# Weight preparation and modulation moved into the programs of the two main phases

## What was changed

The modulation's instructions move into the head of the decay attention's program, in scratch of its tiles; its constant loads are counted by two semaphores, and only the sum `hob` on GpSimd and the output projection on TensorE wait for the second (`ld_late`). The weight preparation moves into the node chain's program, in scratch of its tiles. VectorE does it behind the first input's norm, TensorE ahead of its first transposes. The inputs' norms are called one at a time, ahead of each of the first four time steps, on every engine that has a part in them, the queue of SyncE with the input loads included.

```diff
 def decay_attention_phase(...)
-        N_CONST = 16 * (3 + 7 + 2 + 8 + 6 + 12 + 1 + 1)
+        N_CONST = 16 * (3 + 7 + 6 + 8 + 1)
+        N_LATE = 16 * (2 + 8 + 4 + 1)
...
         def _(sync):
+            sync.dma_start(cT, a["c"].rearrange("b d -> d b"), allow_slow_non_contiguous=True).then_inc(mod_loaded, 16)
+            sync.dma_start(wmod, a["wmod"]).then_inc(mod_loaded, 16)
             loads = [
...
             for p in range(2):
                 sync.sem_inc(x_stored[p], 16)
+            sync.wait_ge(mod_steps, 11)
+            sync.dma_start(mod_rows, mod.rearrange("b k n -> b (k n)")).then_inc(mod_stored, 16)
+            sync.wait_ge(mod_stored, 16)
...
             def s_hob(it, p):
+                gp.wait_ge(ld_late, N_LATE)
...
-            gp.wait_ge(ld_const, N_CONST)
             run(gp, ...
...
+            ve.wait_ge(mod_exp, 1)
+            ve.tensor_scalar(one_ex, ex, 1.0, None, ALU.add).then_inc(mod_steps, 1)
...
             ve.wait_ge(ld_const, N_CONST)
...
-            vector_loads(ac)
+            column_loads(ac)
+            ac.wait_ge(mod_loaded, 32)
+            ac.activation(ex, cT, ACT.Exp, scale=-1.0).then_inc(mod_exp, 1)
+            value_loads(ac)
+            late_loads(ac)
             ac.wait_ge(ld_const, N_CONST)
...
             def s_oproj(it, p):
+                pe.wait_ge(ld_late, N_LATE)
 def node_chain_phase(...)
         def run(eng, inputs, time):
-            for n in range(LANES):
-                inputs(0, n)
             for t in range(-3, 2):
+                if t < LANES - 3:
+                    inputs(0, t + 3)
                 time(0, t, lambda s: s >= 0)
...
         def _(sync):
...
             for c in counts:
                 c.start(sync)
+            for c, (edges, _) in enumerate(WIRING):
+                weight_load(sync, edge[:, 0, c, :], a["We"][edges[1]])
+                weight_load(sync, edge[:, 1, c, :], a["We"][edges[2]])
+            weight_load(sync, wo, a["Wo"].rearrange("c m n -> m c n"))
...
             def input_norm(it, n):
                 input_stats(it, n)
                 input_sums(it, n)
                 input_shift(it, n)
+                if n == 0:
+                    prepare_weights()
...
         def _(pe):
             pe.wait_ge(loaded, N_CONST)
             pe.wait_ge(filled, 2)
             pe.wait_ge(ones_ready, 1)
+            pe.wait_ge(w_loaded, W_ALL)
...
+            pe.wait_ge(WV.sem[0], WV.at("bo", 0))
             free = [None]
...
-    modulation_phase(nc, a, mod_rows)
     decay_attention_phase(nc, a, mod_rows, x_mid)
...
-        chain_weights(nc, a, w)
         node_chain_phase(nc, a, w, mod_rows, x_mid, out)
```

More of the change, by code:

```diff
@@ L100, in start @@
             eng.sem_inc(sem, 1 + lane * len(self.names))
[L103 to L162, removed]
@@ L238, in bank @@
             return ps[:, 4 * p + n, :]
+        scratch = hidden[1][:].rearrange("p m t -> p (m t)")
+        wmod, mod = scratch[:, 0:6 * D], scratch[0:B, 6 * D:12 * D].rearrange("b (k n) -> b k n", k=6)
+        cT, ex, one_ex, silu = (scratch[:, 12 * D + B * i:12 * D + B * (i + 1)] for i in range(4))
+        sign, size = (qm[1][0:B, i, 0:2 * D].rearrange("b (k n) -> b k n", k=2) for i in range(2))
+        gates = mod[:, 2::3, :]
+        mod_loaded, mod_exp, mod_steps, mod_summed, mod_stored = (ctx.enter_context(nc.semaphore("a_" + n)) for n in
+                                                                  ("mod_loaded", "mod_exp", "mod_steps", "mod_summed", "mod_stored"))
         def chunked(ap):
@@ L243, in decay_attention_phase @@
         ld_const = ctx.enter_context(nc.semaphore("a_const_loaded"))
+        ld_late = ctx.enter_context(nc.semaphore("a_late_loaded"))
         picks_ready = ctx.enter_context(nc.semaphore("a_picks_ready"))
@@ L315, in at_step, with column_loads, value_loads @@
             return go
-        def vector_loads(eng):
+        def column_loads(eng):
             for i, n in enumerate(("ln1_w", "ln1_b", "ln2_w", "ln2_b", "q_b", "k_b")):
                 eng.dma_start(cols[:, i:i + 1], a[n].rearrange("(p a) -> p a", a=1)).then_inc(ld_const, 16)
+        def value_loads(eng):
             for half in rounds:
@@ L322, in vector_loads @@
                     cs = slice(D // 2 * half, D // 2 * half + D // 2)
-                    hs = slice(LH // 2 * half, LH // 2 * half + LH // 2)
                     into = [t[:, cs].rearrange("p (m r k) -> p m r k", m=LR, r=2)[:, :, block, :] for t in (vw, rows[:, 0, :])]
@@ L327, in vector_loads, with late_loads @@
                                   allow_slow_non_contiguous=True).then_inc(ld_const, 16)
-                    eng.dma_start(blockmask[:, hs, :].rearrange("p (m r) w -> p m r w", m=LR)[:, :, block, :],
-                                  a["c_blockmask"][:, hs, :].rearrange("p (r m) w -> p r m w", m=LR)[:, block], allow_slow_non_contiguous=True).then_inc(ld_const, 16)
-            eng.dma_start(decb[:], a["dec_b"].rearrange("(a n) -> a n", a=1).broadcast_to([P, LH])).then_inc(ld_const, 16)
-            eng.dma_start(f1b[:], a["f1_b"].rearrange("(m p) -> p m", p=P), allow_slow_non_contiguous=True).then_inc(ld_const, 16)
+            eng.dma_start(decb[:], a["dec_b"].rearrange("(a n) -> a n", a=1).broadcast_to([P, LH])).then_inc(ld_const, 16)
+        def late_loads(eng):
+            for n, b in ((1, "o_b"), (2, "f2_b")):
+                eng.dma_start(rows[:, n, :], a[b].rearrange("(a n) -> a n", a=1).broadcast_to([P, D])).then_inc(ld_late, 16)
+            for half in rounds:
+                for block in range(2):
+                    hs = slice(LH // 2 * half, LH // 2 * half + LH // 2)
+                    eng.dma_start(blockmask[:, hs, :].rearrange("p (m r) w -> p m r w", m=LR)[:, :, block, :],
+                                  a["c_blockmask"][:, hs, :].rearrange("p (r m) w -> p r m w", m=LR)[:, block], allow_slow_non_contiguous=True).then_inc(ld_late, 16)
+            eng.dma_start(f1b[:], a["f1_b"].rearrange("(m p) -> p m", p=P), allow_slow_non_contiguous=True).then_inc(ld_late, 16)
+            for half in rounds:
+                for m in blocks:
+                    rows_in = slice(16 * (LR * half + m), 16 * (LR * half + m) + 16)
+                    eng.dma_start(ow[rows_in, :], a["o_w"].rearrange("(s r m k) n -> s m r k n", s=2, r=2, m=LR)[half, m]).then_inc(ld_late, 16)
         @block.sync
         def _(sync):
+            sync.dma_start(cT, a["c"].rearrange("b d -> d b"), allow_slow_non_contiguous=True).then_inc(mod_loaded, 16)
+            sync.dma_start(wmod, a["wmod"]).then_inc(mod_loaded, 16)
             loads = [
@@ L342, in _ @@
                 sync.dma_start(dst[:], src, allow_slow_non_contiguous=True).then_inc(ld_const, 16)
[L343 to L348, removed]
             for steps in (M, V, S, G):
@@ L575, in s_y @@
                 ve.tensor_tensor(hn[p][:], chunked(bank(p, 2)), hob[p][:], ALU.add).then_inc(V.sig(p, "y"), 1)
+            ve.wait_ge(mod_exp, 1)
+            ve.tensor_scalar(one_ex, ex, 1.0, None, ALU.add).then_inc(mod_steps, 1)
+            ve.wait_ge(mod_steps, 1)
+            ve.reciprocal(ex, one_ex).then_inc(mod_steps, 1)
+            ve.wait_ge(mod_steps, 2)
+            ve.tensor_tensor(silu, cT, ex, ALU.mult).then_inc(mod_steps, 1)
+            ve.wait_ge(mod_summed, 1)
+            for k in range(2):
+                ve.tensor_copy(mod[:, 3 * k:3 * k + 3, :].rearrange("b k n -> b (k n)"), bank(0, k)[0:B, 0:3 * D]).then_inc(mod_steps, 1)
+            ve.wait_ge(mod_steps, 5)
+            for k in (1, 4):
+                ve.tensor_scalar(mod[:, k, :], mod[:, k, :], 1.0, None, ALU.add).then_inc(mod_steps, 1)
+            ve.tensor_scalar(sign, gates, 0.0, 2.0, ALU.is_ge, ALU.mult).then_inc(mod_steps, 1)
+            ve.scalar_tensor_tensor(size, gates, -1.0, gates, ALU.mult, ALU.max).then_inc(mod_steps, 1)
+            ve.wait_ge(mod_steps, 9)
+            ve.tensor_scalar(size, size, 0.25, None, ALU.max).then_inc(mod_steps, 1)
+            ve.wait_ge(mod_steps, 10)
+            ve.scalar_tensor_tensor(gates, sign, -1.0, size, ALU.add, ALU.mult).then_inc(mod_steps, 1)
             ve.wait_ge(ld_const, N_CONST)
@@ L808, in s_f2 @@
                 ins.then_inc(M.sig(p, "f2"), 1)
+            pe.wait_ge(mod_steps, 3)
+            for k in range(2):
+                ins = pe.matmul(bank(0, k)[0:B, 0:3 * D], silu, wmod[:, k * 3 * D:(k + 1) * 3 * D], start=True, stop=True)
+            ins.then_inc(mod_summed, 1)
             pe.wait_ge(ld_const, N_CONST)
@@ L834, in at @@
         return it * (self.slots * self.events * self.by) + ((s + self.ahead) * self.events + k + 1) * self.by
[L837 to L869, removed]
-                load(sync, edge[:, 0, c, :], a["We"][edges[1]])
-                load(sync, edge[:, 1, c, :], a["We"][edges[2]])
-            load(sync, wo[:], a["Wo"].rearrange("c m n -> m c n"))
-            M.start(sync)
-            V.start(sync)
-            sync.wait_ge(loaded, ALL)
-        @block.scalar
```

(139 more changed lines are left out.)

## What the kernel has to compute

```python
mod = (silu(c) @ wmod).reshape(16, 6, 1, 128)
sa, ca, ga, sb, cb, gb = (mod[:, i] for i in range(6))
ga = (2 * (ga >= 0) - 1) * max(abs(ga), 0.25)      # gb likewise
h = layernorm(x) * (1 + ca) + sa
x = x + ga * decay_attention(h)                    # LN, q/k/v, decay, out proj, FFN with GELU
h = layernorm(x) * (1 + cb) + sb
for c in range(6):                                 # node chain; nodes[-1] = h
    q = ew[c, 0] * (nodes[in_q] @ We[eq] + be[eq])
    k = ew[c, 1] * (nodes[in_k] @ We[ek] + be[ek])
    v = ew[c, 2] * (nodes[in_v] @ We[ev] + be[ev])
    o = mha(q, k, v, Wq[c], Wk[c], Wv[c], Wo[c])   # 8 heads of 16
    nodes[c] = act_w[c] * o + q
x = x + gb * (layernorm(nodes[5]) * ln_g + ln_b)
```

## Baseline

| what | value |
|---|---|
| median of 3 runs | 3799.9 us (3798.93 to 3812.18) |
| profiled execution, its time and span | 3799.78 us, 3798.0 us |
| TensorE (PE) busy | 3505.4 us, 92% |
| VectorE (DVE) busy | 2880.3 us, 76% |
| ScalarE (ACT) busy | 2720.7 us, 72% |
| GpSimd (POOL) busy | 1429.4 us, 38% |
| chain that ended last | PE 60%, DVE 4%, ACT 3%, issue 3%, POOL 1% |

### One profiled run, no edit

How to read it: one execution, slowest core, us unless ns; L and a number is a source line. 1 busy time by engine, 2 the same in 40 slices (tenths; PEclk the granted TensorE clock), 3 DMA queues, 4 the chain that set the end, 5 groups by cost and what they waited for, 6 DMA issues and landing times.

```text
span 3798.0 us, 76821 instructions
## 1 busy us (share of the span) xinstructions
PE 3505.4 (92%) x22284; PEld 1580.5 (42%) x22284; DVE 2880.3 (76%) x5857; ACT 2720.7 (72%) x4962; POOL 1429.4 (38%) x1236
## 2 busy tenths in 40 slices
PE   3898988989649999999999999999999999999997
PEld 2555555555424333333333333333333333333333
DVE  3656566566337888888788888878888888888884
ACT  1655555555416888888788888878888888888886
POOL 2333333333233333345433334543343444333432
PEclk9999999999857999999899999999999999999999
DMA  1000000000134443443334444443433444434331
GB/s 29 9 17 10 17 12 14 17 10 16 32 49 60 61 68 60 62 73 66 68 61 68 60 62 73 69 69 60 66 61 61 73 74 68 65 60 64 60 61 35
DMA packets 165189, 191.85 MB, mean 51 GB/s; under 512 B 34672, under 2 KB 89200, under 8 KB 164736
## 3 DMA queue, kind: packets, MB, share of 16 engines
q1 hardware_dynamic: 150784, 184.45, 29.6%
q10 hardware_dynamic: 13952, 1.87, 0.3%
HBM read 23.66 MB, written 8.44 MB: 8 GB/s over the span
## 4 chain that ended last, share of the span: by engine, by line
PE 60%; DVE 4%; ACT 3%; issue 3%; POOL 1%; DMA 0%; ACTq 0%; DVEq 0%; SPq 0%; POOLq 0%
PE b_ps L1473 23%; PE b_ps L1502 18%; PE b_ps L1455 5%; PE b_ps L1546 3%; DVE b_mx L1258 3%; PE b_ps L1554 2%; PE b_ps L1540 2%; PE b_ps L1526 2%; PE b_ps L1533 2%; ACT b_nrows L1394 1%; ACT b_prob L1362 1%; PE b_ps L1510 1%; PE b_ps L1487 1%; ACT b_xi L1341 1%; DVE b_nm L1266 0%
## 5 line engine op out<-in xcount | busy, mean ns | idle before, releaser
L1258 DVE TENSOR_REDUCE b_mx<-b_ps 128x1 f32<-128x512 f32 x3072 | 1956.3, 684 | 341.2 <-PE b_ps L1473 316.2
L1362 ACT ACTIVATE b_prob<-b_ps 128x512 f32<-128x512 f32 x3072 | 1661.5, 595 | 310.4 <-PE b_ps L1487 300.9
L1473 PE MATMUL b_ps<-b_kst,b_qst 48*128 48x512 f32 x3072 | 1152.4, 455 | 39.8 <-DVE b_mx L1258 25.7
L1487 PE MATMUL b_ps<-b_qst,b_kst 50*128 50x512 f32 x3072 | 1150.5, 451 | 2.6 <-ACT b_prob L1362 2.6
L1473 PEld LDWEIGHTS b_ps<-b_kst,b_qst 48*128 48x128 f32 x3072 | 474.0, 188 | 910.6 <-DVE b_mx L1258 722.9
L1502 PE MATMUL b_ps<-b_prob,b_vaug 128*32 128x512 f32 x6144 | 829.3, 612 | 0.0
L1169 POOL TENSOR_TENSOR b_qp<-b_qf,b_splitter 128x512 f32<-128x512 f32 x96 | 100.0, 1041 | 1079.8 <-ACT b_qf L1378 1079.8
L1487 PEld LDWEIGHTS b_ps<-b_qst,b_kst 50*128 50x128 f32 x3072 | 476.5, 186 | 20.3 <-ACT b_prob L1362 14.3
L555 DVE TENSOR_TENSOR a_hidden<-a_ps,a_dec 128x512 f32<-128x512 f32 x256 | 174.8, 690 | 237.1 <-PE a_ps L753 136.1
L633 ACT ACTIVATE a_absd<-a_ps 128x512 f32<-128x512 f32 x256 | 152.5, 596 | 225.4 <-PE a_ps L742 203.7
L1502 PEld LDWEIGHTS b_ps<-b_prob,b_vaug 128*32 128x32 f32 x6144 | 121.3, 108 | 270.9 <-issue 178.8
(11 more groups left out here) (215 smaller groups left out, 4748.1 us busy)
## 6 DMA issues: line engine op xcount, KB each, us to landing
b_kst<-b_kp SPq DMA_DIRECT2D x576, 128.0 KB, 4.4
b_qst<-b_qp SPq DMA_DIRECT2D x576, 128.0 KB, 4.3
a_x<-in_x SPq DMA_DIRECT2D x16, 256.0 KB, 3.0
x_mid<-a_xn SPq DMA_DIRECT2D x16, 256.0 KB, 2.3
b_xi<-x_mid SPq DMA_DIRECT2D x16, 256.0 KB, 2.8
b_xo<-x_mid SPq DMA_DIRECT2D x16, 256.0 KB, 2.7
out<-b_hx SPq DMA_DIRECT2D x16, 256.0 KB, 2.3
a_modb<-mod_rows SPq DMA_DIRECT2D x16, 192.0 KB, 3.4
```

What stands on the lines that cost most here:

```text
L1258: ve.tensor_reduce(mx[s % 2][:, k // CH, k % CH:k % CH + 1], s1_bank[(PAIRS * s + k) % SRING], AX.X, ALU.max).then_inc(max_done.sem, 1)
L1362: ac.activation(prob[n % PRING][:, k % 4, :], s2_bank[(PAIRS * s + k) % SRING], ACT.Exp).then_inc(exp_done.sem, 1)
L1473: pe.matmul(s1_bank[(PAIRS * s + k) % SRING], qst[s % RING][rows, h % 4, c * P:(c + 1) * P].bitcast(FP32R), kst[s % RING][rows, h % 4, :]. ...
L1487: pe.matmul(s2_bank[(PAIRS * s + k) % SRING], kst[s % RING][rows, j, c * P:(c + 1) * P].bitcast(FP32R), qst[s % RING][rows, j, :].bitcast( ...
```

## Measured

Change in run time: -0.51%.

The changed kernel takes 3776.6 us (median of 8 runs, 3773.0 to 3789.7) against 3798.2 us before on the same chips: ratio 0.9949, interval 0.9931 to 0.9966, that is 13 to 26 us less. The profiled execution took 3775.5 us.

The account below looks back on a forecast made before the run. TensorE was taken to bound the chain's steady part, untouched by the change, with gains only at two heads where engines wait. Terms 18 + 11 (29 less 18 given back) - 3 = 26 us gave 3774 us, range 3761 to 3788 us.

Parts of the forecast that it names:

- 18 us at the first head: Start of the attention: loads issued beside the modulation, fewer awaited by the first norm, so 18 us less.
- 29 us at the second: Start of the chain: memsets and first input fit into the weight-load wait; first keys near 1072 us, 29 us earlier.
- 18 us given back between time steps: Chain's first time steps: the other three inputs make each step wait about 6 us, 18 us in all, leaving 11 us.
- 3 us for a later rise of TensorE's clock: Chain's ramp: new gaps delay the clock's rise from 0.50, taken as a cost of 3 us.
- The forecast's way to the other side: Ramp: clock stays at 0.50 some 80 us longer, costing 40 us, ending at 3811 us; slower by over 0.5%: chance 0.05.
- the estimate that the awaited loads land near 22 us: Start of the attention: loads the first norm waits for land near 22 us; the last load landed at 40.52 us before.
- That the late loads would be in when GpSimd's sum `hob` asks for them: Attention: loads not awaited by the first norm should have landed when `hob` needs them; no separate size given.

## Afterwards

### Why the prediction was right or wrong

The forecast was 3774 us (3761 to 3788) as a sum: 18 us at the first head, plus 29 us at the second, minus 18 us given back between time steps, minus 3 us for a later rise of TensorE's clock. The kernel took 3776.6 us, 0.51% less than before (0.34 to 0.69%). The direction and the size came out; the terms did not, and three of the four were mis-sized. The closeness of the sum is luck in part: the profiled executions are 24.4 us apart, because the first head and the part given back came out some 4 and 8 us worse than forecast, and the clock and a stretch that no term held some 7 us each better. The forecast's way to the other side, half clock for some 80 us longer, did not come.

**Main cause.** The gain is mostly the first head's, the start of the attention. The attention's loads used to start behind the modulation and were all awaited; now they are issued beside it, and only part of them is awaited. The first norm starts at 28.30 us and not at 42.55 us, 14.3 us earlier. With the modulation folded in alone it started at 28.01 us, and the attention's last store came 15.7 us earlier. With the loads beside the modulation but all of them awaited it started at 35.28 us, so each of the two halves brings 7 us. With the chain's part alone, and the first head as before, the kernel took 3801.3 us (ratio 1.0005, 0.9985 to 1.0025): without the first head's part the gain is gone. The second head, the start of the chain, adds 5.7 us in the trace, counted from the last store to the chain's sixth projection of keys (186.4 against 192.1 us); with the chain's part alone it was 5.9 us. The two profiled executions are 24.4 us apart: 14.3 us up to the first norm, 6.7 us in the rest of the attention, 5.7 us at the second head, and 2.2 us lost again behind the sixth keys. The medians are 21.6 us apart.

**The first head, 18 us forecast, 14.3 us measured.** The step that failed is the estimate that the awaited loads land near 22 us. They were in at 25.85 us, the last of them issued only at 17.59 us, behind ScalarE's other loads. Two waits ended almost together: the inputs' loads too came in only at 28.3 us, because their issue waits until the store of the modulation has landed, and this store of 48 KB took 10.8 us (12.52 to 23.36 us) among the constant loads; in the kernel before, with nothing else under way, the next program's first loads followed its issue by 2.2 us (11.78 to 13.95 us). By the Trainium skill ("DMA: Bandwidth & Descriptors", section "Issuing engines are not separate DMA queues") transfers begun by different engines run on the same 16 DMA engines and interleave. The trace agrees: SyncE's last load ahead of the store, issued at 7.19 us, took 9.2 us to land, and the store still came in only 7 us after that, while ScalarE's queue was issuing its loads. That the late loads would be in when GpSimd's sum `hob` asks for them held: it ran at 37.47 us without a wait.

**The early start of the chain, 29 us forecast, 27.8 us measured** (first keys 41.7 us after the last store, 69.5 us before). This step held.

**What is given back, 18 us forecast, about 26 us measured.** The advantage from the last store shrank from 27.8 us at the first keys to 21.4 at the first scores, 11.7 at the third keys and 2.0 at the fourth. The change puts the norms of the second to fourth input between the first time steps (the interleaving). The forecast named the right mechanism, engines that serve the next input only after the slot before, but took 6 us for each return where the first cost 6.4 us and the second and third 9.7 us. It left one engine out: VectorE begins the input's statistics only behind the last maximum of its queue, so the whole chain of the norm stands bare, with nothing on TensorE beside it. The chain of waits of the changed kernel (start, us, what) at the third input:

```profile
1095.98 0.74 PE b_ps L1438
1096.74 0.46 DVE b_mx L1189
1097.35 0.69 DVE b_mx L1189
1098.46 0.78 DVE b_stats L1153 x4
1100.00 1.03 POOL b_h_root L1054
1101.26 1.66 ACT b_xi L1283 x4
1102.98 1.26 POOL b_xi L1058
1104.32 1.27 POOL b_xi L1060
1105.72 1.09 PE b_ps L1420 x4
1106.81 1.15 PE b_ps L1438 x2
1107.96 2.00 PE b_ps L1498 x2
```

VectorE, GpSimd, ScalarE and GpSimd again follow each other from 1096.7 us to 1105.7 us, and TensorE stands idle for 8.6 us. Two runs confirm that the interleaving itself loses. Put alone into the kernel before, it made it slower, 3809.9 us (ratio 1.0035, 1.0011 to 1.006), with the sixth keys 9.2 us later, 2.5 us of them in the unchanged weight preparation. Taken out of the changed kernel, with the weights still prepared behind the first norm, it brought the sixth keys 5.3 us earlier (181.1 against 186.4 us) at the same time by the median (3776.7 us). There they stand 10.4 us earlier than with the modulation folded in alone (191.5 us), whose weights still have a program of their own. So in the traces the second head's gain comes from the weight preparation under the first norm, and the interleaving takes part of it away. With the input loads issued one step earlier the first scores and the fourth keys came 5.4 us earlier and no more, so only the second input waited for its load. By the Trainium skill ("PSUM — Partial Sum Buffer", section "Engine vs sequencer instructions") the queues of ScalarE, VectorE and GpSimd are strictly first in, first out. The trace agrees: with the early load the variance was ready at 1049.84 us, and VectorE stood 15.24 us for a root that GpSimd took only behind its splits of the first slot's keys and queries.

**The clock, 3 us of loss forecast, 3.7 us of gain in the profiled execution.** It rose to full speed some 136 us after the last store (the stretch from 1140 to 1150 us has a mean of 0.64), and some 150 us after it before (0.92 from 1180 to 1190 us), so the advantage grew from 2.0 us at the fourth keys to 5.7 us at the sixth. The sign was wrong. Nor is the gain shown to belong to the change: from fourth to fifth keys the ramp took 28.9 us in the kernel before and 25.7 us with the modulation folded in alone, whose chain is the same code as before.

**What no term of the sum held.** The attention of the changed kernel was 6.7 us shorter from the first norm to the last store (982.4 against 989.1 us). Over eight profiled executions that stretch took 980 to 988 us in the five with the folded modulation and 984 to 989 us in the three without, so part of this is the spread between executions.

**What stays open.** By the median the folded modulation alone is worth 7.8 us (0 to 16) and the chain's part alone nothing (5.7 us gained to 9.5 us lost), less together than the 21.6 us of the whole. So the medians would credit the chain's part, added to the fold, with more than the 5.7 us of the trace. The profiled executions of both lost some 12 us in the last part of the chain, at half clock, in code that no edit touched. The eight times of the changed kernel spread over 16.7 us themselves. How often the long end comes in each kernel was not measured, so the split by stages rests on one trace of each kernel and not on these two medians.

### What to carry to other kernels

Overlap at the head of a program pays where work is moved into a wait that ends last: here loads beside a short computation, and a split of what the first step has to wait for, 7 us each. Starting the first unit early is worth only what the following units keep: before a serial chain is put between the steps of a pipeline, follow every engine's program order to the second and third unit, the engine that begins that chain included. Measure such an edit at several points along the ramp, because executions of one kernel differ (here by 16.7 us) by as much as such an edit brings.

### What was not expected of the hardware

- In three of eight profiled executions TensorE fell to half clock some 50 us before the end, although the stage ahead of it showed the same 8.92 us of PE in 10 us as in the others; from the last score by query to the end it took 70.8 to 71.0 us and not 59.2 or 59.3 us.
- The granted clock of a stretch after a long idle time can mislead. Between 50 and 60 us the kernel before shows 1.00, but its pair of 512-column matmuls took 2.07 us; the same pair took 2.07 us in the changed kernel where the clock reads 0.54 (40 to 45 us). With the clock at 1.00 (1213 us in the changed kernel) two 512-column matmuls took 1.06 us.

The timeline row and the window row of the kernel before:

```profile
56.06 2.07 PE L678 MATMUL a_ps<-a_xnT,a_qw 128*128 128x512 f32 x2 [0.93 <-ACT a_xnT L595]
```

```profile
50.00:60.00 10.00, 5.03 (x11) 2.59 (x11) 3.55 (x13) 0.78 (x1) 2.26 (x2) 1.00 0.00 0
```

Here the duration of a known instruction was the surer sign of the clock.
